# Expert sums in the output tensor, constant products on TensorE in its waits, and three reorderings in an attention and mixture-of-experts kernel

### What is the reference?

```
q_trace = scan of 32 RK4 steps over (q, p), driven by x (B=32, T=32, D=256)    # the recurrent stage
h = rmsnorm(q_trace);  q, k, v = h @ wq, h @ wk, h @ wv                        # 16 heads, 4 kv heads, head size 128
q, k = rope(q, cos, sin), rope(k, cos, sin)
attn = softmax(causal(q @ k.T / sqrt(128)))                                    # over the 32 steps of one row of the batch
y = (attn @ v) @ wo + q_trace
h = rmsnorm(y);  top 2 of 8 experts by h @ gate_w, gates = softmax(top values)
out = x + y + sum over e of gate_e * ((silu(h @ w1[e]) * (h @ w3[e])) @ w2[e])   # FF = 896
```

### What does the change do?

The slots of the experts are added directly into the output tensor, which has 128 spare rows more; the internal tensor and the last copy are gone, and SyncE waits for the stores of the sum and for the scatters. TensorE executes 18 products of constants ahead of the token map's products and 10 behind them, into a bank that nobody reads at that time. In every rotation the cosine product of head pair 8 runs inside the step of head pair 7, ahead of the addition of 7, and that of 9 at the start of the step of 8. In the last pair, the second turn of the probabilities comes behind the rest of the output projection.

```
--- before.py
+++ after.py
@@ -42,6 +42,7 @@
 QKV = (QK_HEADS + KVH) * HD
 SLOT_TILES = (TOK * TOPK + E * (P - 1)) // P
 TURNS = 3
+BUSY = (18, 10)
 EXPERT = 2 * DC * FF + FC * D
 RAW = DC * QKV
 ROOM = 14464
@@ -181,7 +182,6 @@
 
 
         h2_dram = nc.dram_tensor("normed_rows", (TOK, D), F32, kind="Internal").ap()
-        sum_dram = nc.dram_tensor("sum", (TOK + P, D), F32, kind="Internal").ap()
 
 
 
@@ -377,7 +377,7 @@
         y_mm, y_ok, y_out, y_free = sem("y_mm"), sem("y_ok"), sem("y_out"), sem("y_free")
 
         x_loaded, x_added = sem("x_loaded"), sem("x_added")
-        sum_ready, out_done = sem("sum_ready"), sem("out_done")
+        sum_ready = sem("sum_ready")
 
 
         HEAD_BANK = (4, 5, 0, 1, 4, 5, 2, 0, 1, 2)
@@ -464,7 +464,7 @@
             load(1)
             sp.wait_ge(prob_ok, 2 * PAIRS)
             by_group = x_tok.rearrange("(g p) n -> p g n", p=P)
-            sum_by_group = sum_dram[0:TOK, :].rearrange("(g p) n -> p g n", p=P)
+            sum_by_group = out[0:TOK, :].rearrange("(g p) n -> p g n", p=P)
             for (lo, hi), to in zip(GATED, x_in):
                 sp.dma_start(to, by_group[:, lo:hi, :]).then_inc(x_loaded, 16)
 
@@ -474,7 +474,7 @@
                 sp.dma_start(sum_by_group[:, lo:hi, :], x2[:, lo:hi, :]).then_inc(sum_ready, 16)
 
             store_sum(0)
-            sp.dma_start(sum_dram[TOK:TOK + P, :], x2[:, 0, :]).then_inc(sum_ready, 16)
+            sp.dma_start(out[TOK:TOK + P, :], x2[:, 0, :]).then_inc(sum_ready, 16)
             sp.wait_ge(wo_mm, 1 + 2 * PAIRS)
             load(2)
             sp.wait_ge(h2_ok, GROUPS)
@@ -487,9 +487,8 @@
                 sp.wait_ge(y_mm, n + 1)
                 load(e)
 
+            sp.wait_ge(sum_ready, 48)
             sp.wait_ge(y_out, 16 * SLOT_TILES)
-            sp.dma_start(out, sum_dram[0:TOK, :]).then_inc(out_done, 16)
-            sp.wait_ge(out_done, 16)
 
         @block.gpsimd
         def _(pool):
@@ -552,7 +551,7 @@
                     pool.wait_ge(ids_ok, 2)
                 pool.wait_ge(y_ok, s + 2)
                 nc.gpsimd.indirect_dma_start(
-                    out=sum_dram, out_offset=bass.IndirectOffsetOnAxis(ap=target_i[:, s:s + 1], axis=0),
+                    out=out, out_offset=bass.IndirectOffsetOnAxis(ap=target_i[:, s:s + 1], axis=0),
                     in_=y_sb[:, s % 2, :], in_offset=None, bounds_check=TOK + P - 1, compute_op=ALU.add).then_inc(y_out, 16)
 
         @block.scalar
@@ -897,6 +896,8 @@
                 dve.wait_ge(swap_ok, (u * HEAD_PAIRS + hp + 1) * 2 + 1)
                 half = swapped[:, hp % ROPE_BUFFERS, :]
                 tt(by_t(half), by_t(half), sin_b, ALU.mult).then_inc(b_ok, 1)
+                if hp == 7:
+                    cos_term(u, 8)
                 if hp in BY_DVE:
                     if hp == 1:
                         dve.wait_ge(s_mm, u * 2 + 1)
@@ -904,11 +905,14 @@
                     tt(rotated(hp), by_head(rope_a[:, hp % ROPE_BUFFERS, :]), by_head(half), ALU.add).then_inc(rot_dve, 1)
 
             def rotate(u, lo, hi):
-                cos_term(u, lo)
-                cos_term(u, lo + 1)
+                if lo == 0:
+                    cos_term(u, 0)
+                    cos_term(u, 1)
                 for hp in range(lo, hi):
+                    if hp == 8:
+                        cos_term(u, 9)
                     sin_term(u, hp)
-                    if hp % 2 == 0 and hp + 2 < hi:
+                    if hp % 2 == 0 and hp + 2 < 8:
                         cos_term(u, hp + 2)
                         cos_term(u, hp + 3)
 
@@ -1394,8 +1398,8 @@
             u = PAIRS - 1
             project_out(u - 1, 1, heads=(0, 12))
             turn_probs(u, 0, LAST_PROB[0])
+            project_out(u - 1, 1, heads=(12, H))
             turn_probs(u, 1, LAST_PROB[1])
-            project_out(u - 1, 1, heads=(12, H))
             mix_values(u, 0, LAST_MIX[0])
             mix_values(u, 1, LAST_MIX[1], source=scores[:, 0, :])
             project_out(u, 0, to=LAST_OUT[0])
@@ -1410,11 +1414,17 @@
             mm(bank[2][:, n:2 * n], ones, flat, start=True, stop=True).then_inc(cum_mm, 1)
 
 
+            def keep_busy(n):
+                for _ in range(n):
+                    mm(bank[7][:, 0:PAIR], ones, const[:, 0:PAIR], start=True, stop=True)
+
+            keep_busy(BUSY[0])
             for i in range(TOPK * GROUPS):
                 pe.wait_ge(placed, TOPK + 2 + i // GROUPS + 1)
                 last = mm(bank[3][:, 0:4 * (SLOT_TILES + 1)], at_place[:, i, :], tile_maps[:, :, i, :],
                           start=(i == 0), stop=(i == TOPK * GROUPS - 1))
             last.then_inc(ids_mm, 1)
+            keep_busy(BUSY[1])
 
 
             pe.wait_ge(tiles_ok, 3)
@@ -1530,7 +1540,7 @@
     }
     nc = bacc.Bacc("TRN2", target_bir_lowering=False, num_devices=1)
     args = [nc.dram_tensor(n, a.shape, mybir.dt.from_np(a.dtype), kind="ExternalInput").ap() for n, a in arrays.items()]
-    out = nc.dram_tensor("out", (TOK, D), F32, kind="ExternalOutput").ap()
+    out = nc.dram_tensor("out", (TOK + P, D), F32, kind="ExternalOutput").ap()
     build(nc, *args, out)
     r = run_bass_kernel_spmd(nc, [arrays], core_ids=[0])
-    return np.asarray(r.results[0]["out"]).reshape(B, T, D)
+    return np.asarray(r.results[0]["out"])[0:TOK].reshape(B, T, D)
```

### What does the profiler show before the change?

The page is one execution under the profiler, slowest core; times in us unless marked ns, Lnnn a source line. Parts: engine busy times, 40 slices in busy tenths (PEclk is TensorE's granted clock), DMA queues, the critical chain, the costliest instruction groups (busy, mean ns, idle before and its releaser), DMA issues.

```text
span 606.0 us, 31755 instructions
## 1 busy us (share of the span) xinstructions
PE 526.2 (87%) x13027; PEld 481.8 (80%) x13028; DVE 404.9 (67%) x991; ACT 317.6 (52%) x838; POOL 100.8 (17%) x77
## 2 busy tenths in 40 slices
PE   4999999999697879988897782699999999999992
PEld 4888888888596868878786772589999999999981
DVE  3666666666478958839826729477777777787770
ACT  4555555555563734634643520366666666666650
POOL 0000000000022300300300000222333233233322
PEclk9999999999788989979978875599999999999997
DMA  5700000000500000000007135006655921122123
GB/s 160 317 0 0 0 0 0 0 0 0 183 0 3 2 1 3 1 2 1 1 0 253 47 109 174 27 13 213 184 163 146 349 40 19 33 35 30 22 27 87
DMA packets 21483, 40.06 MB, mean 66 GB/s; under 512 B 1984, under 2 KB 15680, under 8 KB 21184
## 3 DMA queue, kind: packets, MB, share of 16 engines
q1 hardware_dynamic: 16992, 33.53, 15.8%
q0 software_dynamic: 4464, 6.16, 6.0%
HBM read 34.44 MB, written 6.29 MB: 67 GB/s over the span
## 4 chain that ended last, share of the span: by engine, by line
PE 76%; DVE 12%; issue 6%; ACT 4%; POOLq 0%; DVEq 0%; POOL 0%; ACTq 0%
PE bank L1259 25%; PE bank L1171 14%; PE bank L1465 12%; PE bank L1193 7%; PE bank L1343 7%; PE bank L1454 3%; DVE split_inputs L945 2%; DVE work L894 2%; DVE work L899 2%; ACT work L588 2%; DVE work L904 1%; PE bank L1326 1%; PE bank L1379 1%; PE bank L1301 1%; PE bank L1426 1%
## 5 line engine op out<-in xcount | busy, mean ns | idle before, releaser
L1259 PE MATMUL bank<-split_weights,split_inputs 128*128 128x448 f32 (+1 forms) x600 | 143.5, 389 | 12.2 <-ACT work L641 10.1
L1259 PEld LDWEIGHTS bank<-split_weights,split_inputs 128*128 128x128 f32 x600 | 114.5, 195 | 24.5 <-ACT work L641 11.8
L995 DVE TENSOR_TENSOR split_weights<-work,split_weights 128x896 fp32r<-128x896 f32 x96 | 102.6, 1091 | 30.2 <-ACT split_weights L719 30.1
L1171 PE MATMUL bank<-work 128*32 128x64 f32 x5384 | 109.7, 224 | 8.3 <-ACT work L576 7.6
L719 ACT ACTIVATE split_weights<-work 128x896 fp32r (+1 forms) x96 | 87.8, 942 | 31.3 <-issue 30.1
L1171 PEld LDWEIGHTS bank<-work 128*32 128x32 f32 x5384 | 86.3, 110 | 12.9 <-issue 7.7
L1465 PE MATMUL bank<-work 128*128 x322 | 73.4, 379 | 0.5 <-ACT work L756 0.5
L514 POOL TENSOR_TENSOR work<-work 128x512 f32<-128x512 f32 x20 | 27.3, 1364 | 269.4 <-DVE work L899 269.4
L588 ACT ACTIVATE work<-bank 128x64 f32<-128x64 f32 x256 | 43.3, 221 | 51.5 <-PE bank L1171 51.5
L1259 PE MATMUL bank<-split_inputs,split_weights 128*128 128x256 f32 x480 | 64.4, 294 | 5.0 <-DVE split_inputs L888 1.8
L1259 PEld LDWEIGHTS bank<-split_inputs,split_weights 128*128 128x128 f32 x480 | 61.6, 201 | 6.7 <-issue 3.9
(11 more groups left out here) (144 smaller groups left out, 599.5 us busy)
## 6 DMA issues: line engine op xcount, KB each, us to landing
work<-w SPq DMA_DIRECT2D x24, 896.0 KB, 6.6
work<-wqkv SPq DMA_DIRECT2D x1, 2688.0 KB, 10.6
work<-wo SPq DMA_DIRECT2D x1, 1792.0 KB, 14.6
normed_rows<-trace SPq DMA_DIRECT2D x1, 1024.0 KB, 10.5
drive<-drive_in SPq DMA_DIRECT2D x1, 864.0 KB, 6.4
work<-x_tok SPq DMA_DIRECT2D x1, 768.0 KB, 4.7
sum<-drive SPq DMA_DIRECT2D x1, 768.0 KB, 3.8
work<-wqkv SPq DMA_DIRECT2D x1, 384.0 KB, 4.1
```

What stands on the lines that cost most here:

```text
L995: tt(up_piece(par, q, 1), raw_piece(turn, q), as_f32(up_piece(par, q, 0)), ALU.subtract).then_inc(up_low, 1)
L1171: last = mm(bank[to][own, 0:W], scale_of[scale][:, own], x, start=start, stop=stop, skip_group_check=True)
L1259: last = mm(out, stat_of(a), move_of(b), start=(at == 0), stop=(at == n - 1))
```

### What were the times without the change?

| what | value |
|---|---|
| time, median of 3 runs | 606.76 us (605.43 to 607.55) |
| the profiled execution, its own time | 607.82 us |
| its span in the profile | 606.0 us |
| TensorE busy (matmul) | 526.2 us, 87% of the span |
| VectorE busy | 404.9 us, 67% |
| ScalarE busy | 317.6 us, 52% |
| GpSimd busy | 100.8 us, 17% |
| mean granted TensorE clock | 0.933 of full speed |
| share of the chain that ended last: PE, DVE, issue, ACT | 76%, 12%, 6%, 4% |
| in that chain, the 14 instructions of a tile's down projection (L1465, 256 columns, float32, full clock) | 3.02 us |

### Faster or slower?

New time over old: 0.9644, so faster.

The changed kernel took 585.04 us (median of 4 runs, 584.20 to 586.69) against 607.15 us (median of 4, 605.43 to 608.73) in the same job. The ratio is 0.9644, with a 95% interval of 0.9606 to 0.9682: 22 us less. In the two profiled executions the span went from 606.0 to 582.7 us, 23.3 us less, and the mean granted clock from 0.933 to 0.958.

What follows compares the result with a forecast made beforehand. The large term was taken to be TensorE's idle time and slow clock in the attention pairs, not the tail. 17.1 - 1.3 + 4.0 + 5.5 + 0.8 = 26.1 us off 606.8 gives 580.7 us, range 575 to 589.

Steps and rivals of the forecast that it cites:

- the pair term: Three attention pair bodies: the cosine ahead of the addition removes TensorE's wait and clock drop, 5.7 us each, 17.1 us.
- the tail: End of the kernel: without the final copy of the sum 5.5 us go, a little end overhead stays.
- the fillers: Products of constants around the token map: it finishes sooner and the first expert tile runs at full clock, 4.0 us.
- the last probabilities: Last pair: the later turn of its second probabilities fills TensorE's wait for the second softmax, 0.8 us gained.
- the first rotation: Rotation outside the pairs: its ninth and tenth cosines come later, a loss of 1.3 us.
- a clock that stays low: Likelier shortfall, named beside a new wait in the pairs: costs 3 to 8 us; no chance of its own given.
- The way to the other side: Expert stage: scatters into the output tensor take 10.3 us against a slot's 8.86 us, giving 614 us; slower 0.02.

### Why was the prediction right in its range and main cause, and off in four of its terms?

**The time.** Predicted were 580.7 us, in a range of 575 to 589; measured were 585.04. The terms added up to 26.1 us; the medians differ by 22.1 us and the two traces by 23.3 us. That this is close is in part luck: the pair term, the tail and the fillers were put 3.7, 1.55 and 0.3 us too high, and the last probabilities and the first rotation erred by 1.9 and 0.85 us the other way.

**Main cause: right.** The prediction said that most of the gain comes from the three attention pairs, where TensorE stood idle for 3.31 us ahead of the second value projection because the ninth cosine on VectorE waited behind an addition and four subtractions; the ScalarE copy that TensorE waits for follows that cosine. That was the main cause. With the ninth and tenth cosines moved and nothing else changed, the kernel took 592.44 us beside 605.02 us before (ratio 0.9774); with them alone moved back in the changed kernel, 597.79 us (ratio 0.9852, against 0.9644). That is 12.6 to 13.7 us of the 22.

**The two parts of a pair's cost: right in kind.** It counted 3.3 us of wait and about 2.5 us of slow clock behind it. When the wait was kept but filled with repeated products, the kernel became 6.6 us faster, 2.0 us per pair by the trace, and the granted clock behind the wait stayed at 1.00. By "HAM oscillation" in the page "TensorE: Matmul & The Clock Gate" of the Trainium skill, where TensorE waits for a DMA in every round of a loop and its clock falls in that wait, it pays the return from the low clock in every round. This case's traces agree, though the wait here is for ScalarE: 0.50 to 0.53 for 5.9 us behind the wait of the second body, and none once it was filled.

**The pair term: too large.** It was put at 17.1 us and measured 13.4. The step that failed is that the clock drop simply goes with the wait, and that it costs the same in each of the three bodies. With the wait gone, the clock fell at the joints instead, where the next pair's scores are followed by the next body's first projections: 44 products took 7.03 instead of 5.54 us at the first joint, 48 took 7.11 instead of 6.01 us at the second, 2.6 us together. The prediction had named a clock that stays low, for 3 to 8 us, as a likely shortfall. With the cosines moved alone the same happened (7.01 and 6.92 us), so it belongs to this part. In all five traces without the long wait the clock fell at the second joint; at the first it fell in two of them. In the two traces with the wait and in the one where it was filled, it fell at neither, and there too TensorE waited 1.71 to 2.25 us between the scores of the second joint. So the fall did not merely move with the drop of the clock, for with the wait filled there was no drop at either place. Two products of constants behind the scores left the 48 products of the second joint at 7.00 us; five brought them to 6.11 us but took 4.11 us themselves. Why the clock falls at a joint in one trace and not in another is open. The page "TensorE: Matmul & The Clock Gate" of the Trainium skill says in "What's actually happening" that the window in which the clock's monitor looks is free-running and does not start anew with the kernel, so that the moment of a change varies from run to run; that fits, but no run here varied that moment alone. The other 1.1 us of the term lies mostly in the first body, which had less to give back: before the change the clock behind its wait was low for 3.4 us only, where the prediction took the 5.9 us of the second body for all three, and its own first 48 products took 7.05 instead of 6.69 us after the change.

**The tail: too large.** The final copy of the sum, now gone, was put at 5.5 us with "a little end overhead" left. It gave 3.95 us. The last scatter lands about 580.4 us (576.72 + 3.7), and the span ends at 582.7: 2.3 us remain. Before, the copy was issued at 599.77 us and took 5.8 us to land, with only 0.4 us behind it.

**The last probabilities: too small.** The turn of the last pair's second probabilities, which now comes behind the rest of the output projection, was put at 0.8 us, and its stretch gave 2.7. Only about 1.2 us of that is the turn's own: with the cosines moved alone, and with the wait filled alone, the stretch, from the last scores to the projection of the last pair's first half, took 17.14 us in its old order, and 15.97 us with the turn later. The other 1.5 us is clock: the 12 products behind the turn took 2.69 us in the trace before, at a mean of 0.62, and 1.67 us in those two traces without any move of the turn. What brought the clock back there is open; only one trace of the kernel before exists.

**The fillers: right.** The products of constants were put at 4.0 us; the trace gives 3.7, and without them the stretch is 3.65 us longer (the medians say 2.8 us, within the noise). The clock rose about 5.7 us after they began, the token map took 2.23 instead of 3.65 us and the first tile 5.13 instead of 7.62 us. About 1.2 us of it comes from the earlier start of the first tile and 2.5 us from the tile itself. With the cosines back in their old places the clock fell again within the ten later products, and the stretch took 27.29 instead of 26.45 us.

**The first rotation: too large, as far as it shows.** Here the two cosines come later. It lost 0.9 us from the last of its projections to the first scores; the prediction put it at 1.3 us. The pairs began 0.45 us later, which is within the spread of this point among the three traces with the old places (191.2 to 193.1 us).

**The way to the other side**, scatters slower in the output tensor, did not come: up to the last scatter the tiles took 200.97 us before and 201.10 after, and 201.0 to 201.3 us in the other six traces.

### What carries over to other kernels?

An engine's order can hold another one up by far more than the instruction itself: look for the wait that recurs in a loop body, find the producer that was ready in time but stood behind work nobody needed yet, and count the slow clock behind the wait too. But a recovered clock is not safe: here it fell at a small wait elsewhere in every trace without the long wait, so give such a term a discount. Where a wait cannot be removed, filling it with work that nobody reads can be worth more than it costs, if it fits into the wait: twelve repeated instructions per body gained 6.6 us, while ten instructions of constants behind each pair's scores cost about 2 us. And read a stretch in more than one trace before a line of a ledger is put down to an edit.

### What did the runs show of the hardware?

- Repeating products in a wait made the kernel faster: 36 more instructions, 6.6 us less.
- The granted clock fell behind small gaps: at the first joint after gaps of 0.7 and 1.1 us, when the products behind them had run for about 1 us, and at the second behind a gap of 1.95 to 2.34 us between 128x32 products. It did not fall in other traces with gaps of 1.71 to 2.25 us at the second joint.
- 18 products of constants, 36 instructions, took 10.78 us, with the rise of the clock 5.7 us in; in another trace they took 9.28 us, with the rise about 2.6 us in. The first expert tile had waited 5.4 us for the same rise before the change.
- Indirect adds into the output tensor landed in a median of 4.3 us, as into the internal one (4.4 us). From the last landing to the end of the execution it was 2.3 us with an indirect add last and 0.4 us with the direct copy last.
